# A fused graph and expert kernel: halved VectorE operations, and TensorE's output layer ahead of the edge products, in the second stage

### What does this kernel compute?

```python
def _L0_gnn_ref(x, edge_row, edge_col, edge_val, weight_l, bias_l, weight_r, bias_r):
    h = x @ weight_l
    msgs = edge_val[:, None] * h[edge_col]
    agg = jax.ops.segment_sum(msgs, edge_row, num_segments=N)
    return agg + bias_l + x @ weight_r + bias_r

def _L0_ffn_ref(x, Wr, br, W1, b1, g1, be1, m1, v1, W2, b2, g2, be2, m2, v2, Wo, bo):
    w = jax.nn.softmax(jnp.mean(x, axis=0) @ Wr + br, axis=-1)     # 8 experts, all computed
    h = jax.nn.relu(_bn(jnp.einsum('bfd,edh->bfeh', x, W1) + b1, g1, be1, m1, v1))
    h = jax.nn.relu(_bn(jnp.einsum('bfeh,ehk->bfek', h, W2) + b2, g2, be2, m2, v2))
    y = jnp.einsum('bfeh,ehd->bfed', h, Wo) + bo
    return jnp.einsum('bfed,fe->bfd', y, w)

x = x + _L0_gnn_ref(_layernorm(x), src, dst, edge_weight, ...)
x = x + _L0_ffn_ref(_layernorm(x)[None], ...)[0]
x = x + _L1_gnn_ref(_layernorm(x), src, dst, edge_weight, ...)
x = x + _L1_ffn_ref(_layernorm(x)[None], ...)[0]
```

### Which lines change?

On VectorE the one-hot table, the lower part of the messages and the lower part of the activations (after both layers) are each made by two operations of half the size in place of one. On TensorE, in slots that have an output layer, it is issued before the edges of the slot. The products and the semaphores' counts are the same.

```diff
@@ TensorE, the slot loop
                     if s in AT[0]:
                         layer(0, AT[0][s])
+                    if s in AT[3]:
+                        outputs(AT[3][s])
                     if s < EGROUPS:
                         edges(s)
-                    if s in AT[3]:
-                        outputs(AT[3][s])
                     if s in AT[1]:
                         layer(1, AT[1][s])
@@ VectorE, one_hot
-                    nc.vector.tensor_tensor(hot[:, s % 2, :, 0:n], iota_f[:, 0:n].unsqueeze(1).broadcast_to([P, U, n]),
-                                            rel_f[:, s * U:s * U + U].unsqueeze(2).broadcast_to([P, U, n]),
-                                            ALU.is_equal).then_inc(s_hot, 1)
+                    for at in (0, U // 2):
+                        c = s * U + at
+                        last = nc.vector.tensor_tensor(hot[:, s % 2, at:at + U // 2, 0:n],
+                                                       iota_f[:, 0:n].unsqueeze(1).broadcast_to([P, U // 2, n]),
+                                                       rel_f[:, c:c + U // 2].unsqueeze(2).broadcast_to([P, U // 2, n]),
+                                                       ALU.is_equal)
+                    last.then_inc(s_hot, 1)
@@ VectorE, lower_messages
-                    nc.vector.tensor_tensor(mlo[:, s % 2, :, :], got[:, s % RING0, :, :],
-                                            mhi[:, s % 2, :, :].bitcast(F32), ALU.subtract).then_inc(s_mlo, 1)
+                    for part_of in (slice(0, U // 2), slice(U // 2, U)):
+                        last = nc.vector.tensor_tensor(mlo[:, s % 2, part_of, :], got[:, s % RING0, part_of, :],
+                                                       mhi[:, s % 2, part_of, :].bitcast(F32), ALU.subtract)
+                    last.then_inc(s_mlo, 1)
@@ VectorE, lower_half
-                    nc.vector.tensor_tensor(hlo[l][:, :, 0:w], rl[:, :, 0:w], hhi[l][:, :, 0:w].bitcast(F32),
-                                            ALU.subtract).then_inc(s_lo[l], 1)
+                    for f in range(F):
+                        last = nc.vector.tensor_tensor(hlo[l][:, f, 0:w], rl[:, f, 0:w], hhi[l][:, f, 0:w].bitcast(F32),
+                                                       ALU.subtract)
+                    last.then_inc(s_lo[l], 1)
```

### What does the profiler show before the change?

One profiled execution on the slowest core, in us unless ns is written; L12 is line 12 of the kernel. 1 busy time (PEld: TensorE's weight loads), 2 busy tenths in 40 slices (PEclk: granted clock), 3 DMA queues, 4 the chain that ended last, 5 costly groups with the idle time before them and its releaser, 6 DMA issues. The chain is left out here.

```text
span 2926.4 us, 54480 instructions
## 1 busy us (share of the span) xinstructions
PE 2587.1 (88%) x19092; PEld 2409.5 (82%) x19092; DVE 2165.7 (74%) x5110; ACT 1559.8 (53%) x3295; POOL 1933.7 (66%) x1696
## 2 busy tenths in 40 slices
PE   5799935799999999999999994589999999999999
PEld 5789825788888888888888873489999999999999
DVE  8898836578788878878887755677777777777773
ACT  3477636788888888888888752111212121212112
POOL 0355548777777877777777302777777777777770
PEclk9999966799999999999999997699999999999999
DMA  2133345332333333233333104778888888888880
GB/s 75 6 77 83 83 126 156 94 104 83 116 111 96 101 109 114 82 114 109 96 101 108 61 22 132 208 202 214 207 209 216 214 206 216 216 213 206 213 212 23
DMA packets 241962, 390.31 MB, mean 133 GB/s; under 512 B 43642, under 2 KB 115218, under 8 KB 241426
## 3 DMA queue, kind: packets, MB, share of 16 engines
q0 software_dynamic: 163072, 310.24, 40.9%
q1 hardware_dynamic: 78324, 74.90, 8.0%
q10 hardware_dynamic: 288, 1.61, 0.1%
HBM read 343.43 MB, written 43.19 MB: 132 GB/s over the span
## 5 line engine op out<-in xcount | busy, mean ns | idle before, releaser
L1408 POOL DMA_INDIRECT f_got<-h_tab,list_cols x784 | 956.9, 1221 | 272.8 <-issue 212.6
L2120 POOL DMA_INDIRECT n_got<-h_tab,edge_cols x784 | 807.4, 1030 | 238.5 <-issue 228.1
L1689 DVE TENSOR_TENSOR f_hlo<-edge_cols,f_hhi 128x1024 fp32r<-128x1024 f32 (+1 forms) x208 | 241.9, 1163 | 273.8 <-ACT f_hhi L1497 273.8
L1584 PE MATMUL bank<-f_mhi,f_hot 128*128 128x256 f32 x1168 | 318.1, 304 | 116.4 <-DVE f_mlo L1683 116.4
L2184 ACT ACTIVATE n_hrh<-bank 128x512 fp32r<-128x512 f32 x196 | 117.0, 597 | 535.1 <-PE bank L2253 535.1
L1492 ACT ACTIVATE edge_cols<-bank,f_shf,f_scl 128x512 f32<-128x512 f32 (+1 forms) x416 | 297.0, 746 | 155.3 <-PE bank L1399 122.4
L1467 ACT ACTIVATE f_got<-f_got,list_cols 128x256 f32<-128x256 f32 x784 | 332.6, 496 | 67.2 <-DMA f_got<-h_tab,list_cols 67.0
L1584 PEld LDWEIGHTS bank<-f_mhi,f_hot 128*128 128x128 f32 x1168 | 239.2, 205 | 133.1 <-issue 129.1
L2231 PE MATMUL bank<-n_got,n_hot_h 128*128 128x256 f32 x784 | 242.4, 309 | 104.9 <-DMA n_got<-h_tab,edge_cols 63.0
L1585 PE MATMUL bank<-f_mlo,f_hot 128*128 128x256 f32 x1168 | 310.2, 298 | 0.0
L400 POOL DMA_INDIRECT list<-runs,off_i x98 | 157.7, 1610 | 218.8 <-DVE off_i L759 99.1
(11 more groups left out here) (329 smaller groups left out, 7829.5 us busy)
## 6 DMA issues: line engine op xcount, KB each, us to landing
f_got<-h_tab,list_cols POOLq DMA_INDIRECT x784
n_got<-h_tab,edge_cols POOLq DMA_INDIRECT x784
n_rows<-acc_tab SPq DMA_DIRECT2D x24, 256.0 KB
out_rows<-n_rows SPq DMA_DIRECT2D x24, 256.0 KB
h_tab<-acc SPq DMA_DIRECT2D x37, 128.0 KB
edge_cols<-in_w SPq DMA_DIRECT2D x16, 256.0 KB, 3.4
acc<-in_x SPq DMA_DIRECT2D x4, 896.0 KB
h_tab<-hbuf SPq DMA_DIRECT2D x7, 512.0 KB, 3.0
```

The costliest lines, as they stand in the source:

```text
L1408: nc.gpsimd.indirect_dma_start(got[:, s % RING0, u, :], None, h_tab[0], bass.IndirectOffsetOnAxis(gidx0[:, s * U + u:s * U + u + 1], 0), b ...
L1584: nc.tensor.matmul(tile_bank(t), lhs, mhi[:, s % 2, u, :], start=begins, stop=False)
L1689: nc.vector.tensor_tensor(hlo[l][:, :, 0:w], rl[:, :, 0:w], hhi[l][:, :, 0:w].bitcast(F32), ALU.subtract).then_inc(s_lo[l], 1)
L2120: nc.gpsimd.indirect_dma_start(got[:, s % RING, u, :], None, h_tab[1], bass.IndirectOffsetOnAxis(gidx[:, s * U + u:s * U + u + 1], 0), bou ...
```

### What were the times without the change?

| | |
|---|---|
| median of 3 | 2931.56 us (2926.8 to 2934.11) |
| profiled execution, its own time | 2928.32 us |
| its span | 2926.4 us |
| granted TensorE clock, mean | 0.948 |
| busy: TensorE, VectorE, ScalarE, GpSimd | 88%, 74%, 53%, 66% of the span |

### Did it help?

The edit saved 1.4% of the run time.

The changed kernel takes 2892.3 us (median of 6, 2888.32 to 2897.73) against 2933.59 us before (median of 6): a ratio of 0.9861, with a 95% interval of 0.9846 to 0.9877. That is 41 us less. The profiled execution took 2884.11 us, less than each of the six; its span is 2882.2 us, and the mean granted clock 0.953 (0.948 before).

The account below looks back on a forecast made before the run. The prediction took TensorE as the fullest engine, its edge products waiting for `mlo`, with ScalarE's rounding pacing the loop afterwards. Reordering -40, halves +15 and gathers -5 summed to -30 us, so 2902 us, range 2872 to 2930.

Parts of the forecast that it names:

- Beginning the output layer ahead of the edges removes TensorE's wait for the lower messages: TensorE, odd and even slots' steady part: output layer needs only `hlo`, so starts 1.14 us earlier; nearly all 1.2 us per stall removable.
- The wait is worth 58 us, of which 40 are gained; then the rounding on ScalarE paces the loop: TensorE's edge products waiting for `mlo`: about 58 us over roughly 1000 us; 40 us gained, the rest returning through ScalarE's rounding.
- The halves cost 15 us: VectorE: six splits per pair of slots, about 0.1 us each, 50 us over the stage, mostly hidden in idle time; 15 charged.
- Letting gathers through gives only about 5 us, in the first slots: GpSimd: halves shorten gathers' waits for VectorE operations, but GpSimd already waits for `mlo`; about 5 us, where messages wait for gathers.
- The sum, -30 us, and the range, 2872 to 2930: Whole kernel: -40 + 15 - 5 = -30 us, so 2902 us, range 2872 to 2930; chance of faster 0.74.
- The strongest rival: VectorE, with 50 us more work, becomes the pace; reordering moves the wait to outputs; about 2950 us; chance of slower 0.13.

### Why was the prediction right in its direction, and wrong in where the gain lay?

The main cause of the measured 41 us is two limits taken away together. The first was the order of the waits on TensorE: its edge products waited for the messages' lower part, 52.7 us between 620 and 1600 us of the span. The second stood just behind it: GpSimd's gathers, many of them held up by the VectorE operation during which they began. With the order alone changed the kernel took 2916.75 us against 2932.89 (16 us less); with the halves alone 2938.49 us (6 us more); with both 2892.3 us against 2933.59. With one gather in four left out, the order alone took 2842.52 us and the order with the halves 2854.15 us, so the halves help only by letting gathers through. Some of the 41 us, up to 15 by an estimate below, may come by way of TensorE's clock. The two waits in the kernel before, 620 to 1600 us:

```profile
POOL f_got L1408 <- DVE f_mlo L1683: 54.4, 78, 3.1
PE bank L1584 <- DVE f_mlo L1683: 52.7, 47, 2.3
```

- **"Beginning the output layer ahead of the edges removes TensorE's wait for the lower messages."** Right: with the order alone that wait went from 52.7 us to zero between 620 and 1600 us.
- **"The wait is worth 58 us, of which 40 are gained; then the rounding on ScalarE paces the loop."** That depends on what else is changed. With the order alone only 16 us were gained, since gathers paced the loop: ScalarE, which had waited for no gather in this stretch, waited 64.6 us for them. With the halves already made, the same reordering gave 46 us (2938.49 to 2892.3), and then TensorE's waits are indeed those for the activations' lower part (19.0 us) and for ScalarE's ReLU (12.1 us). The size and the limit fit the whole change, by way of a condition that the prediction did not have. The rows ahead of the prediction show how near the gathers were, but not that they would hold the reordering to 16 us. 250 gathers of 1232 ns in 400 us, each with a gap of 0.3 us behind it, leave some 17 us free, or about 50 us over the 1235 us of the stage that have gathers. Then the mean gather grew to 1274 ns, which took 33 us of it for 784 gathers; by this estimate 17 us were left. Why gathers grew longer was not tried; the traces show 88 of them beginning during the messages' lower part, where 76 did before, and longer holds during the other two operations.
- **"The halves cost 15 us."** They cost 6 us with the old order, and 12 us (2842.52 to 2854.15 us) with the new order and one gather in four left out, so as a charge the figure is about right. A split takes 0.06 us of VectorE, where the prediction had 0.1. On top of the new order with all gathers the halves gave 25 us.
- **"Letting gathers through gives only about 5 us, in the first slots."** This is the step that failed. The first 30 slots gave about that (182 us before, 177.5 after), but from 620 to 1600 us of the span the halves took ScalarE's wait for gathers from 64.6 to 1.2 us. The reason given for the small figure, that GpSimd already waited for others, held for the kernel before and no longer once the reordering had taken that wait away.
- **The sum, -30 us, and the range, 2872 to 2930.** The time lies in it, and in part by luck. The prediction priced the order at 40 us as if the gathers would follow, and the gathers at 5 us as if they did not matter; the first holds only because the second is wrong. It also left out the clock: from the 31st lower part of the messages to the last, the kernel before spent 31 us at 1.2 GHz and the changed one none. If TensorE's work took twice its time there, that is worth 15 us at most. The strongest rival had VectorE as the pace and 2950 us. With the halves alone TensorE's wait for the messages' lower part did grow, to 61.2 us, and the time to 2938.49 us; with both changes its second half came true in part, since the wait did move from the edges to the outputs, but 19.0 us of it and not 52.7.

How the hold works is seen in single gathers. With the order alone, the second gather shown begins while the messages' lower part is being made; with the whole change it is the first one. The order alone, on GpSimd:

```profile
1244.18 1.07 POOL L1408 DMA_INDIRECT f_got<-h_tab,list_cols  x1 [0.30 <-issue]
1245.56 1.97 POOL L1408 DMA_INDIRECT f_got<-h_tab,list_cols  x1 [0.30 <-issue]
```

and on VectorE:

```profile
1244.29 1.22 DVE L1689 TENSOR_TENSOR f_hlo<-edge_cols,f_hhi 128x1024 fp32r<-128x1024 f32 x1
1245.43 1.22 DVE L1683 TENSOR_TENSOR f_mlo<-f_got,f_mhi 128x1024 fp32r<-128x1024 f32 x1
```

The whole change, on GpSimd, and on VectorE, where x2 are two halves with their time together:

```profile
1243.31 1.50 POOL L1408 DMA_INDIRECT f_got<-h_tab,list_cols  x1 [0.30 <-issue]
1245.12 1.01 POOL L1408 DMA_INDIRECT f_got<-h_tab,list_cols  x1 [0.30 <-issue]
```

```profile
1243.24 1.29 DVE L1688 TENSOR_TENSOR f_mlo<-f_got,f_mhi 128x512 fp32r<-128x512 f32 x2
```

A gather alone takes 1.01 us. The one that began 0.13 us into a whole operation took 0.96 us more, the one that began 0.07 us into a pair of halves 0.49 us more: it got through at the seam. Over all gathers that began between 650 and 1600 us, what they took beyond 1.01 us adds up to 162 us with the order alone and 119 us with the whole change, although the latter has more gathers in the stretch. Of that, gathers that began during the messages' lower part account for 76 us (0.86 us each) and 19 us (0.18 us each). The Trainium skill, page "SBUF — State Buffer", section "SBUF: two separate sides", says that VectorE and GpSimd share one pair of ports under an exclusive lock held for the whole instruction, and that a VectorE operation with two SBUF inputs takes it against a GpSimd operation that reads SBUF. The trace of the kernel before agrees: a gather that began during the messages' lower part took 0.84 us more, where 0.96 us of the operation were left on average. It does not hold for every gather of the other kernels, as the last section shows.

The three splits are not alike. With the new order, halving the one-hot table and the lower messages gave 2880.85 us, halving the activations' lower part gave 2918.75 us and nothing, and all three 2892.3 us. By ratio (0.9834 against 0.9861) the third split costs about 8 us, but the two intervals overlap, so its size is not settled. The table and the messages were not halved apart from each other, so which of the two matters is not shown. The seam that the single gathers and the sums above show is that of the messages.

### What carries over to other kernels?

Before a wait is priced, add up for every other engine in the same stretch its busy time and the gaps between its instructions: the one that is nearly full caps what removing the wait can give, and a cap of some 50 us (GpSimd had 17 us of 400 free) is one to reckon with when the wait is worth 58. When two parts of a change are priced apart, ask of each what it is worth after the other is made: here the order was worth 16 us alone and 46 us behind the halves. Where GpSimd issues gathers beside VectorE, the length of VectorE's operations with two inputs in SBUF is a cost of the gathers, worth paying 0.06 us a split for only while GpSimd sets the pace. Look at the clock too when stalls of TensorE are removed: here it stayed at its upper level once they were gone.

### What did the runs show of the hardware that was not expected?

- An operation that reads one input from PSUM does not hold a gather: 87 gathers began during the gated output sums of the kernel before (between 650 and 1600 us) and took 0.3 us beyond 1.01 us in all. During the lower messages 76 gathers took 63.9 us more.
- A gather can be held through more than one VectorE operation. In the kernel before no gather of that stretch took over 1.04 us beyond its 1.01. With the order alone, every operation whole, 11 of 598 took over 1.2 us more, up to 1.86: ten began 0.4 us into the activations' lower part and were held through the messages' lower part right behind it. In the changed kernel 26 of 617 took over 1.2 us more, up to 2.78, though each operation is half as long. One that began in the second half of a one-hot table was held through both halves of the lower messages that followed:

```profile
1250.45 2.40 POOL L1408 DMA_INDIRECT f_got<-h_tab,list_cols  x1 [0.30 <-issue]
```

```profile
1249.48 1.28 DVE L1679 TENSOR_TENSOR f_hot<-xn,rel_f 128x512 fp32r<-128x512 f32 x2
1250.69 1.28 DVE L1688 TENSOR_TENSOR f_mlo<-f_got,f_mhi 128x512 fp32r<-128x512 f32 x2
```

Gathers that began during the table took 0.57 us more each in the changed kernel, against 0.32 before, and those that began during the activations' lower part 0.33, against 0.31. Why one seam serves and another does not was not tried and stays open.
